# Cross-attention and quantized FFN on one core: the order of the head, its banks, and products of weights on 64-row halves

**Trace summary.** The page is one execution under the profiler, slowest core; times in us unless marked ns, Lnnn a source line. Parts: engine busy times, 40 slices in busy tenths (PEclk is TensorE's granted clock), DMA queues, the critical chain, the costliest instruction groups (busy, mean ns, idle before and its releaser), DMA issues.

```text
span 712.9 us, 14876 instructions
## 1 busy us (share of the span) xinstructions
PE 666.2 (93%) x4578; PEld 575.2 (81%) x4578; DVE 638.3 (90%) x1698; ACT 554.9 (78%) x1321; POOL 509.1 (71%) x794
## 2 busy tenths in 40 slices
PE   5879999999999999999999999999999999999874
PEld 5757888888888888888888888888888888888662
DVE  2655999999999999999999999999999999999994
ACT  2545888888888888888888888988898888888653
POOL 4025877877887788878877787778777877888440
PEclk9778999999999999999999999999999999999996
DMA  7045454655546564555536574555646564555510
GB/s 193 22 120 126 127 150 128 165 139 146 131 118 155 130 177 129 147 128 148 157 99 161 129 191 128 132 131 129 161 123 166 129 161 128 139 132 120 150 52 16
DMA packets 169454, 94.68 MB, mean 133 GB/s; under 512 B 5536, under 2 KB 164896, under 8 KB 169248
## 3 DMA queue, kind: packets, MB, share of 16 engines
q1 hardware_dynamic: 169376, 93.73, 51.5%
HBM read 49.14 MB, written 44.56 MB: 131 GB/s over the span
## 4 chain that ended last, share of the span: by engine, by line
PE 55%; DVE 21%; POOL 12%; issue 7%; ACT 3%; DMA 1%; SPq 0%; DVEq 0%; POOLq 0%; ACTq 0%
PE score_ps L931 11%; PE free_ps L915 6%; POOL prob L402 5%; PE score_ps L953 4%; PE score_ps L957 4%; PE v_ps L893 4%; DVE prob L726 4%; PE score_ps L954 3%; POOL g_lo L395 3%; PE v_ps L895 3%; PE v_ps L894 3%; PE g_ps L839 3%; PE g_ps L840 3%; PE g_ps L841 3%; DVE rowsum L730 2%
## 5 line engine op out<-in xcount | busy, mean ns | idle before, releaser
L395 POOL TENSOR_TENSOR g_lo<-g_full,g_hi 128x308 fp32r<-128x308 f32 x240 | 191.2, 797 | 81.2 <-ACT g_full L503 79.9
L402 POOL TENSOR_TENSOR prob<-prob,rowrcp 128x924 f32<-128x924 f32 (+1 forms) x128 | 163.0, 1274 | 12.8 <-DVE rowrcp L735 12.8
L931 PE MATMUL score_ps<-vp,prob_t 128*128 128x128 f32 (+1 forms) x1280 | 154.6, 276 | 1.9 <-DVE prob L726 1.9
L931 PEld LDWEIGHTS score_ps<-vp,prob_t 128*128 128x128 f32 (+1 forms) x1280 | 148.9, 193 | 2.8 <-DVE prob L726 2.7
L479 ACT ACTIVATE g_hi<-g_ps 128x308 fp32r<-128x308 f32 x240 | 104.8, 437 | 15.7 <-PE g_ps L841 9.8
L511 ACT ACTIVATE vst<-v_ps 122x512 f32<-122x512 f32 (+1 forms) x160 | 99.4, 621 | 17.0 <-PE v_ps L895 15.1
L503 ACT ACTIVATE g_full<-g_ps 128x308 f32<-128x308 f32 x240 | 105.9, 441 | 0.0
L719 DVE TENSOR_REDUCE rowmax<-score_ps 128x12 f32<-128x924 f32 (+1 forms) x128 | 96.0, 792 | 10.5 <-PE score_ps L957 10.5
L730 DVE TENSOR_REDUCE rowsum<-prob 128x12 f32<-128x924 f32 (+1 forms) x128 | 95.2, 784 | 8.6 <-ACT prob L523 8.6
L538 ACT ACTIVATE ht<-free_ps 128x512 bf16<-128x512 bf16 x64 | 38.2, 597 | 83.1 <-PE free_ps L976 83.1
L726 DVE TENSOR_TENSOR prob<-score_ps,rowmax 128x924 f32<-128x924 f32 (+1 forms) x128 | 100.8, 789 | 0.0
(11 more groups left out here) (115 smaller groups left out, 1484.3 us busy)
## 6 DMA issues: line engine op xcount, KB each, us to landing
vp<-vp_dram SPq DMA_DIRECT2D x64, 576.0 KB, 5.2
vp_dram<-vst SPq DMA_DIRECT2D x64, 308.0 KB
vp_dram<-vst SPq DMA_DIRECT2D x32, 256.0 KB
vp_dram<-vst SPq DMA_DIRECT2D x32, 180.0 KB
x_in<-x_dram SPq DMA_DIRECT2D x16, 256.0 KB, 5.1
vp_dram<-vst SPq DMA_DIRECT2D x32, 128.0 KB
out_dram<-out_sb SPq DMA_DIRECT2D x16, 256.0 KB, 4.8
vp<-vp_dram SPq DMA_DIRECT2D x64, 40.0 KB, 5.2
```

The lines of the kernel that those rows point to most:

```text
L395: pool.tensor_tensor(lo, g_full[:, n % 2, :].rearrange("p (b k) -> p b k", b=GROUP), hi.bitcast(F32), ALU.subtract).then_inc(g_split, 1)
L402: pool.tensor_tensor(part, part, rowrcp[:, j % 2, h0:h1].unsqueeze(2) .broadcast_to([128, h1 - h0, KEYS]), ALU.mult).then_inc(p_ready, 1)
L931: last = pe.matmul(y_ps, prob_t[0:P_ROWS[c], c, :], vp[0:P_ROWS[c], s, c, :], start=(c == 0), stop=(c == P_CHUNKS - 1))
```

**Timings so far.**

| what | value |
|---|---|
| median of 3 runs | 716.5 us (715.1 to 716.93) |
| profiled execution, its own time | 714.72 us |
| span of its profile | 712.9 us |
| TensorE matmuls (PE), busy | 666.2 us, 93% |
| VectorE (DVE), busy | 638.3 us, 90% |
| ScalarE (ACT), busy | 554.9 us, 78% |
| GpSimd (POOL), busy | 509.1 us, 71% |

**Task.**

```python
def _L0_xattn_ref(x, context, Wq, Wk, Wv, Wo, bo):
    q = x @ Wq
    k = context @ Wk
    v = context @ Wv
    ...
    sim = jnp.einsum('bhid,bhjd->bhij', q, k) * SCALE
    attn = jax.nn.softmax(sim, axis=-1)
    out = jnp.einsum('bhij,bhjd->bhid', attn, v)
    out = out.transpose(0, 2, 1, 3).reshape(B, Nq, INNER_DIM)
    return out @ Wo + bo
def _L0_ffn_ref(x, w_gate, w_up, w_down):
    ...
    gate = jax.nn.silu(_bitlinear(x, w_gate))
    up = _bitlinear(x, w_up)
    return _bitlinear(gate * up, w_down)
x = x + _L0_xattn_ref(_layernorm(x, axis=-1), ctx_768, ...)
x = x + _L0_ffn_ref(_layernorm(x, axis=-1), ...)
```

**Modification.** The loads of Wk and Wq come in two halves, and the weights lie in 128 rows (two sets of heads, one in rows 0 to 63 and one in rows 64 to 127) in place of 64. Successive matmuls of A and of W' alternate between the two sets of rows. The first group's G gets four banks of its own (g_ps and the three of score_ps) and follows A's parts piece by piece; the list of each engine in step 0 is laid out anew. The first scores stand ahead of all fills of V', the fills of the first three steps are 8, 4 and 3 in place of 10, 3 and 2, and take several banks in turn. Twelve matmuls of the identity stand at the start. The rounding of the FFN weights is two operations, one on VectorE and one on ScalarE, in step 0. Each `if i == 0:` guards the line below it. The lists of step 0 up to the first fills are now, on ScalarE: `ctx_hi_part(0)`, `lead_at(0, 1)`, `first_g(0, 4)`, `lead_at(2, 3)`, `first_g(4, 8)`, `lead_wp(0)`, `first_g(8, 12)`, `lead_wp(1)`, `xt_lead`, `first_g(12, 16)`, `ctx_hi_part(1)`, `lead_wp(2, 3)`; on VectorE: `split_at(0, 1)`, `stats_pair`, `first_g(0, 4)`, `stats_pair`, `split_at(2)`, `first_g(4, 8)`, `split_at(3)`, `split_wp(0)`, `first_g(8, 12)`, `split_xt`, `first_g(12, 16)`, `split_wp(1)`, and on as in the diff.

```diff
+FIRST_FILLS = ((0, 8), (8, 12), (12, 15))
+FIRST_BANKS = (3, 0, 2, 3, 0, 2, 3, 0, 2, 3, 2, 3, 2, 3, 2)
...
+def v_bank(n):
+    return FIRST_BANKS[n] if n < len(FIRST_BANKS) else 3
+def v_bank_free(n):
+    return max((m + 1 for m in range(n) if v_bank(m) == v_bank(n)), default=0)
...
+    if i < V_LEAD:
+        return [(f, 0) for f in range(*FIRST_FILLS[i])]
+    return [(f, (i + V_LEAD) // TURN) for f in range(V_FILLS) if f * TURN // V_FILLS == (i + V_LEAD) % TURN]
...
+        wq_raw = prob.rearrange("p a b c -> p (a b c)")[:, 0:8 * DIM].rearrange("p (h d) -> p h d", d=DIM)
+        wk_raw, wv_raw = (vst.rearrange("p a n -> p (a n)")[:, n * 8 * CTX_DIM:(n + 1) * 8 * CTX_DIM]
+                          .rearrange("p (h d) -> p h d", d=CTX_DIM) for n in range(2))
+        wo_raw = vp.rearrange("p a c d -> p (a c) d")[:, 0:8, :]
...
+        FIRST_G = (g_ps, *(score_ps[:, n, :] for n in range(3)))
...
+            for half in range(2):
+                hs = slice(half * HC, (half + 1) * HC)
+                sp.dma_start(wk_raw[:, hs, :], wk_d[:, hs, :]).then_inc(wk_loaded[half], 16)
+                sp.dma_start(wq_raw[:, hs, :], wq_d[:, hs, :]).then_inc(wq_loaded[half], 16)
+                if half == 0:
+                    load_ctx(0, 0)
...
+                    act.activation(vst[0:rows, n // 2, n % 2 * 512:(n % 2 + 1) * 512], SETUP[v_bank(tv * V_FILLS + f)][0:rows, :],
+                                   ACT.Copy).then_inc(v_copied, 1)
...
+                copy_early(0)
+                copy_early(1)
+                copy_early(2)
                 copy_ht()
+                copy_early(3)
                 copy_next_g(0)
+                copy_early(4)
...
                 exp_scores(1, 12, HEADS)
+                if i == 0:
+                    whole_weights()
...
-                    dve.tensor_scalar(wf_raw, wf_raw, -ROUND, 1.0, ALU.add, ALU.min).then_inc(wf_step, 1)
...
-                    dve.tensor_scalar(tern[:, :, :], wf_raw, -1.0, None, ALU.max).then_inc(tern_ready, 1)
...
+                    dve.tensor_scalar(wf_raw, wf_raw, ROUND + 1.0, ROUND - 1.0, ALU.min, ALU.max).then_inc(wf_step, 1)
...
+                    first_g(12, 16)
...
+                if i == 0:
+                    split_wp(1)
+                if i == 0:
+                    split_wp(2)
+                if i == 0:
+                    split_wp(3)
+                if i == 0:
+                    ternary_weights(0)
...
+                if i == 0:
+                    ternary_weights(1)
                 if scores:
                     s_max(0)
...
+                if i == 0:
+                    ternary_weights(2)
...
+            pe.wait_ge(ident_ready, 1)
+            for n in range(12):
+                pe.matmul(g_ps[:, 0:128], ident[:, :], ident[:, :], start=True, stop=True)
+            pe.wait_ge(ident_ready, 2)
...
+            def half_rows(raw, c, n):
+                return raw[c % 2 * HEAD_DIM:(c % 2 + 1) * HEAD_DIM, c // 2 * HC + n, :]
+            def make_a(c0):
+                pe.wait_ge(wk_loaded[c0 // 2], 16)
+                pe.wait_ge(wq_loaded[c0 // 2], 16)
+                for n in range(HC):
+                    for c in (c0, c0 + 1):
+                        last = pe.matmul(SETUP[c][0:CTX_DIM, n * DIM:(n + 1) * DIM], half_rows(wk_raw, c, n),
+                                         half_rows(wq_raw, c, n), start=True, stop=True)
+                        if n == HC - 1:
+                            last.then_inc(a_ready, 1)
+            def first_g(h0, h1):
+                if h0 == 0:
+                    pe.wait_ge(ctx_split, 1)
+                pe.wait_ge(at_split, h0 // HC + 1)
+                for h in range(h0, h1):
+                    if h >= 4:
+                        pe.wait_ge(g0_split, h - 3)
+                    make_g(FIRST_G[h % 4], 0, h)
+            def first_x():
+                pe.wait_ge(at_split, HC)
+                pe.wait_ge(xn_done, 1)
+                transpose_xn(0, 0, SETUP[3][:, 0:TOKENS])
...
+                def make_wp(c0):
+                    if c0 == 0:
                         pe.wait_ge(wv_loaded, 16)
                         pe.wait_ge(wo_loaded, 16)
-                        pe.wait_ge(g0_split, HEADS)
-                    if c == 3:
-                        pe.wait_ge(wp_split, 1)
+                        pe.wait_ge(at_split, 2)
+                    else:
+                        pe.wait_ge(at_split, 3)
+                        pe.wait_ge(xt_split, 1)
                     for n in range(HC):
-                        h = c * HC + n
-                        last = pe.matmul(WP_BANK[c][0:CTX_DIM, n * DIM:(n + 1) * DIM], wv_raw[:, h, :], wo_raw[:, h, :],
-                                         start=True, stop=True)
-                    last.then_inc(wp_ready, 1)
+                        for c in (c0, c0 + 1):
+                            last = pe.matmul(SETUP[c][0:CTX_DIM, n * DIM:(n + 1) * DIM], half_rows(wv_raw, c, n),
+                                             half_rows(wo_raw, c, n), start=True, stop=True)
+                            if n == HC - 1:
+                                last.then_inc(wp_ready, 1)
...
+                    if v_bank_free(tv * V_FILLS + f) >= 1:
+                        pe.wait_ge(v_copied, v_bank_free(tv * V_FILLS + f))
+                    if tv * V_FILLS + f == 0:
+                        pe.wait_ge(wp_split, HC)
...
+                def make_early(n):
+                    if n < len(early):
+                        make_v(*early[n])
+                def average_weights():
+                    pe.wait_ge(wf_summed, 1)
+                    pe.wait_ge(wp_split, 2)
+                    pe.matmul(up_ps[:, 0:3], mean_ones[:, :], wsum[:, :], start=True, stop=True)\
+                        .then_inc(wmean_ready, 1)
...
+                    make_a(0)
+                if i == 0:
+                    make_a(2)
+                if i == 0:
+                    first_g(0, 4)
+                if i == 0:
+                    first_g(4, 8)
+                if i == 0:
+                    make_wp(0)
+                if i == 0:
+                    first_g(8, 12)
+                if i == 0:
+                    first_x()
+                if i == 0:
+                    first_g(12, 16)
+                if i == 0:
+                    make_wp(2)
                 make_scores()
+                make_early(0)
+                make_early(1)
+                make_early(2)
+                make_early(3)
+                if i == 0:
+                    average_weights()
+                make_early(4)
                 make_next_g(0)
                 transpose_h()
...
+    def halves(a):
+        return a.reshape(HEAD_DIM, 2, 2, HC, -1).transpose(2, 0, 1, 3, 4).reshape(2 * HEAD_DIM, 2 * HC, -1)
```

More of the change, by code:

```diff
@@ L75, in fills_at @@
         return []
-    ahead = range(V_LEAD + 1) if i == 0 else [V_LEAD]
-    return [(f, (i + a) // TURN) for a in ahead for f in range(V_FILLS)
-            if f * TURN // V_FILLS == (i + a) % TURN]
+    if i < V_LEAD:
+        return [(f, 0) for f in range(*FIRST_FILLS[i])]
+    return [(f, (i + V_LEAD) // TURN) for f in range(V_FILLS) if f * TURN // V_FILLS == (i + V_LEAD) % TURN]
 def steps(step):
@@ L173, in build @@
         SETUP = (*free_ps, v_ps)
-        WP_BANK = (free_ps[0], free_ps[1], v_ps, free_ps[0])
-        wq_loaded = sem("wq_loaded")
-        wk_loaded = sem("wk_loaded")
+        FIRST_G = (g_ps, *(score_ps[:, n, :] for n in range(3)))
+        wq_loaded = [sem("wq_loaded0"), sem("wq_loaded1")]
+        wk_loaded = [sem("wk_loaded0"), sem("wk_loaded1")]
         wv_loaded = sem("wv_loaded")
@@ L468, in xt_lead, with lead_at @@
                 act.activation(xt_hi[:, q, :], use, ACT.Copy).then_inc(xt_hi_done, 1)
-            ctx_hi_part(0, 0, 1)
-            ctx_hi_part(1, 1, 1)
-            for c in range(HEADS // HC):
+            def lead_at(c):
                 act.wait_ge(a_ready, c + 1)
@@ L480, in g_lead @@
                                .rearrange("p (b k) -> p b k", b=GROUP), ACT.Copy).then_inc(g_hi_done, 1)
-            xt_lead(0, g_ps[:, 0:TOKENS], 0)
-            for h in range(HEADS):
-                g_lead(SETUP[h % 4], h, 0, h)
+            def first_g(h0, h1):
+                for h in range(h0, h1):
+                    g_lead(FIRST_G[h % 4], h, 0, h)
             def step(i, j, g, turn):
                 k, p, q = j % GROUP, (j // GROUP) % 2, j % 2
-                fills = fills_at(i)
+                early, fills = fills_at(i)[:-3], fills_at(i)[-3:]
                 def copy_pt(n):
@@ L510, in copy_v, with copy_early, whole_weights @@
                         act.wait_ge(v_stored[n // 2], 16 * (tv * V_STORES[-1] + V_STORES[c]))
-                    act.activation(vst[0:rows, n // 2, n % 2 * 512:(n % 2 + 1) * 512], v_ps[0:rows, :], ACT.Copy)\
-                        .then_inc(v_copied, 1)
+                    act.activation(vst[0:rows, n // 2, n % 2 * 512:(n % 2 + 1) * 512], SETUP[v_bank(tv * V_FILLS + f)][0:rows, :],
```

(147 more changed lines are left out.)

30 lines of the change are left out of this document (4 added, 26 removed).

**Forecast.** The prediction took the head to bound the kernel: 13.5 us saved by step 1's scores, about 1 back for two moved fills, 2 added for overlapping products, about 14.5 us in sum. It forecast 702 us, range 697 to 709.

**Outcome.** Change in run time: -3.0%.

The changed kernel takes 695.47 us (median of 4 runs, 694.65 to 695.96) against 716.71 us (4 runs, 715.1 to 717.92): ratio 0.9704, 95% interval 0.9682 to 0.9725. That is 21.2 us less.

What follows compares the result with a forecast made beforehand.

Steps and rivals of the forecast that it cites:

- the head bounds and its saving reaches the end almost whole: Whole kernel: from step 1 on TensorE's work per step is unchanged, so the head's saving should reach the end almost whole.
- The 1 us that was taken off for the two fills moved to steps 1 and 2: Steps 1 and 2: two fills moved there from step 0 cost about 1 us back at full clock, more at half.
- the first scores would stand near 25 us: Head, step 0: first scores near 25 us instead of 40.66, 15 earlier.
- The length of VectorE's work up to them: Head: splits of G (7.7 us), of A, one of W' and statistics take VectorE about 12 to 13 us, from roughly 12.
- the forecast let A begin near 5.5 us: Start of head: half of the weights is enough, so A begins near 5.5 us; its products started at 7.98 before.
- the scores of step 1 beat the forecast: Start of step 1: its scores begin near 43.5 us instead of 56.98, 13.5 us saved.
- the stretch from the first scores to those of step 1 would take 18.5 us: Step 0: 8.5 us to the first maximum, then maxima and shifts (about 3), rounding (2.33), sums and the next split.
- the 8.5 us up to the first maximum: VectorE, step 0: splits of W' and FFN weights' sum, mean and scaling precede the first maximum; mean waits for four fills.
- The rounding was priced at its old 2.33 us: Step 0, after maxima and shifts: a rounding of 2.33 us, ahead of sums and the next split.
- products on two halves overlap: A and W': if two 64-row products really overlap, each shrinks by up to 3 us, most hidden behind VectorE.
- The 2 us added for the overlap in the sum: Forecast sum: 2 us of gain added for overlapping 64-row products in A and W'.
- The rival, that copies waiting for stores at half clock would eat the lead: ScalarE before the exponentials: three store waits of 4.2 us, TensorE at half clock; about 717 us; no chance of its own.

**Why the gain was larger than predicted.**

The main cause of the gain is the new order of the head (its loads in halves among it): of 21.2 us the order alone gives 17. Of the pieces of it that were undone one at a time the fills of V' in several PSUM banks are the largest. (A and W' are the folded weights, G and V' their products with the context; the first maximum below is VectorE's first row maximum of the softmax.) With the new order alone, without the identity matmuls and with the 64-row products not alternating, the kernel took 698.44 us against 715.7 (ratio 0.9756, 17.3 us); with the fast products alone, in the old order, 712.49 us (3.2 us). The weights lay in 128 rows in both. With the fills put back into one bank the changed kernel took 700.49 us, 5.7 us more by the ratios; with the old sequence of A, G and W', 697.75 us, about 3 more; with the first scores behind the first four fills, 697.0, and with ten fills in step 0 in place of eight, 693.69, neither clear of it. So about half of what the order gives is not pinned on one piece. Not undone by themselves were the loads in halves, the place of the normalised x, G's own banks and the FFN weights' rounding on two engines.

**That the head bounds and its saving reaches the end almost whole: right.** The scores of step 1 came 21.7 us earlier, the last step's maximum 20.6 us earlier, and the medians of the times are 21.2 us apart. The 1 us that was taken off for the two fills moved to steps 1 and 2 came as priced: these two steps took 1.0 us more together than before.

**That the first scores would stand near 25 us: wrong, they stand at 19.35, and this is the step that failed.** The length of VectorE's work up to them was put at 12 to 13 us and is 11.3 (7.88 to the end of the last split of G at 19.2). Its start was mis-sized: the forecast let A begin near 5.5 us but VectorE only at roughly 12, and gave no reason for the 6.5 us between, which fit a wait for the whole of A at its old pace (7.1 us). VectorE has the first split of A at 7.88 us and the first of G at 9.89; before, G's came at 17.29. Of the 8.3 us by which the scores of step 1 beat the forecast (35.24 against 43.5), this step is 5.7 and the next one 2.6. Of the 7.4 us by which G's splits began earlier, the speed of the products is the smaller part (1.5): with slow products and no identity matmuls A began at 4.28 us instead of 7.98, since its loads come in halves and into 128 rows, and the first split of G still came at 11.42. With fast products in the old order it came at 14.57 only, because G waited there until 12.8 us for the normalised x, which the new order puts behind twelve of the sixteen G. How much the halves of the loads give was not measured.

**That the stretch from the first scores to those of step 1 would take 18.5 us: it took 15.9.** Of the 8.5 us up to the first maximum, 6.9 were needed, since the four fills ran in 2.85 us, in three banks at full clock; before they took 8.6 (31.82 to 40.44), one at a time, at the half clock. The rounding was priced at its old 2.33 us and takes 0.95.

**That products on two halves overlap: right, and worth nothing beside the identity matmuls.** Eight of them (sixteen records in the trace) take 1.1 us alternating and 1.6 not. The Trainium skill ("TensorE: Matmul & The Clock Gate", Part 3, packing small matmuls) says that small matmuls in different row groups run at the same time; the trace agrees, with a factor of 1.5. But a kernel without the alternation measured the same as the one with it (694.48 us, ratio 0.9706 against 0.9704): VectorE, busy 4.9 of each 5 us between 10 and 20 us, sets the pace. The identity matmuls alone could go as well (694.54 us); only without both did the kernel take 698.44 us. The 2 us added for the overlap in the sum were an error that hid part of the other one.

**The rival, that copies waiting for stores at half clock would eat the lead: its events happened in part, its price did not.** It reckoned with three waits of 4.2 us. Only one copy waited for a store, the fifth fill's, and 1.35 us; ScalarE began the first exponential at 28.95 us, just after VectorE's shift of the first twelve heads.

```profile
27.84 0.60 ACT L526 ACTIVATE vst<-free_ps 122x512 f32<-122x512 f32 x1 [1.35 <-DMA vp_dram<-vst]
...
28.95 0.98 ACT L546 ACTIVATE prob<-prob 128x924 f32<-128x924 f32 x1
```

The clock did stand at half from about 29 to 39 us, and VectorE waited 4.25 us for the scores of step 1 in it; but in the kernel before it waited 4.61 us at this place.

**What stayed open.** Step 0 to step 1, between first maxima, fell from 16.1 to 11.4 us; one bank for the fills gives 2.4 of these 4.8 us back, and two more fills in step 0 give 1.0. Both at once and the rest were not tried. The traces place 4.2 of the 4.8 us between VectorE's split of step 1's x and the scores of step 1: 50.54 to 56.98 us before, where TensorE makes three fills that wait 2.9 us for ScalarE's copies, and 33.00 to 35.24 after, with one fill and no such wait. The rounding of the FFN weights, two passes on VectorE in the old kernel (2.33 and 1.43 us), did not hold up the second maximum: it ended at 54.7 us, and VectorE then waited those 4.61 us for the scores.

Putting the first scores ahead of the fills did nothing that could be seen: with the scores behind the four fills the stretch from VectorE's first work to the first maximum was as long as with them ahead (18.35 us both), since VectorE itself waits for those fills, through the FFN weights' mean.

**What to carry to other kernels.**

In a prologue of many small dependent products, look first at the waits of the engine that does the elementwise work, not at the speed of the products: here the change of order alone took away 13 of VectorE's 25 us of waits ahead of the first maximum and 17 us of the time, and making the products up to three times faster in the old order gave 3 us. Give a fill, copy, store chain more than one bank; here one bank cost the wait for each copy, and then the clock as well (5.7 us). Before putting work earlier in one engine's list, ask what its consumer waits for otherwise.

**What the runs showed of the hardware.**

**While TensorE ran products on 64 rows the clock did not rise.** In the kernel before, TensorE ran the sixteen 64-row products of A without a gap from 7.98 to 15.1 us at 0.214 us a record (two for each product), the pace of the 1.2 GHz level: sixteen records took 1.63 us in W' of the kernel with the order alone, at 2.4 GHz. The clock rose only during the G matmuls that followed, on 96 rows (0.256 us each, then 0.143 from about 19.5 us). In the kernel with the order alone A ran from 4.28 to 9.8 us at the same low pace, and the clock rose some 5 us into G; without the identity matmuls but with the halves alternating it stayed low as well, from 4.43 to 8.7 us, and rose some 2 us into G. Once high, it held through those 1.63 us of W' in the kernel with the order alone; in W' of the kernel before, after a gap of 1.12 us, it fell back to the 1.2 GHz level. No run tells which property of these products goes with this. The Trainium skill ("TensorE: Matmul & The Clock Gate", "What's actually happening") says that activity releases the throttle; the rise during G agrees, and the 7.1 us of 64-row products ahead of it stand against a plain reading of it. Up to the first fall the profile's clock column reads 1.00, also where the durations are those of the lower level.

**Loads into 128 partitions were faster than into 64.** Wq, 512 KB in one transfer, landed 6.3 us after its issue in the kernel before and 4.2 us in the kernel that changed only the products (and so the layout); in the stretch from 4 to 8 us the queues moved 209 and 356 GB/s. The Trainium skill ("SBUF — State Buffer", Door 1) says that DMA bandwidth depends on how many of the 16 SBUF ports the partitions reach, and that 64 partitions reach half; the trace agrees.
